# Two attention layers on eight cores: the product with V split into two blocks two iterations apart, q/k projected in sixes and taken from PSUM

## The chip, the cores and the metric

One Trainium2 chip, eight cores. Each core takes one image of the batch and runs the whole program on it; nothing passes between cores. The time is that of the slowest core, in device microseconds. Before the change it was 545.4 us (median of 3 runs, 545.4 to 546.52).

## The reference, cut to what matters

Two layers of the same form, on x of shape (8, 512, 32, 32), that is 512 channels and T = 1024 positions for each image, float32, with 8 heads of 64 channels:

```python
xn = group_norm(x, 32 groups) * w + b
q, k, v = conv1x1(xn, wq, wk, wv) + biases
attn = softmax(q^T k / sqrt(64))         # per head, 1024 x 1024
x = x + conv1x1(attn v^T, wp) + bp
```

## The kernel before, in words

**Precision.** A float32 operand is split into a high part that TensorE takes exactly (fp32r) and the rest. The q/k/v and output projections sum three products (`TERMS`: high x high, high x low, low x high). The scores need two matmuls for each 512 columns, since q and k parts are stacked over 128 rows. Of the transposed probabilities, six of eight key tiles (`KP`) go through PSUM and are split into `probs_t` (fp32r) and `probs_t_low` (f16); the other two (`KD`) are split by GpSimd into a `pair` of f16 tiles that a DMA transposes.

**The main loop.** For each layer n, iteration g runs over 64 blocks of 128 queries (head h = g // 8) and three more (LAG = 3). In iteration g, TensorE transposes the probabilities of block g-3 (`transpose`, T below, line 937), computes the scores of block g (`scores`, S, line 920), three matmuls of the q/k projection of a later head (`project_qk`, line 857; four such pieces make one half head, number i), and in every fourth iteration (g % 4 == 2) the whole product with V of four blocks (`probs_v(k)`, lines 956 to 971): six full matmuls with `probs_t`, two with the pair, six and four half-width ones with the low parts.

**The other engines in iteration g.** ScalarE (ACT): two copies `probs_high` (line 537) of the transposed tiles, the exponential `exp` (line 526), the q/k outputs `qk_out` (line 482: PSUM to `qk_full`) and `qk_high` (line 493: `qk_full` to the high part), and every fourth iteration `copy_out` and `out_high`. VectorE (DVE): two `probs_low` (line 731), `row_inverse` (line 725), `row_max` (line 719), `out_sum`, the low parts of the weights (line 743). GpSimd (POOL): `qk_low` (line 402), `normalise` (line 375), `split_pair` (lines 387, 390), `split_out` (line 415). The SP queue issues every DMA of the loop: `put_qk` (two DMAs into `k_lh`, three into `q_parts`), weight loads, and one transposing DMA for each block (`flip_pair`).

**What sets the order.** Every engine runs its instructions in the order in which they are written; semaphores join them. The order is written by hand: `COPY_AT`, `SUM_AT`, `SPLIT_OUT_AT`, `SPLIT_AT`, `OUT_PIECE_AT` give the iteration of a step, and `exp_early` puts the exponential of an iteration with g % 4 == 2 ahead of the next iteration. Waits that matter below: T(g) waits for the low parts of T(g-1), since both use the two banks `ps_t`; S(g) waits for exp(g-2), since the scores have two buffers; exp(g) waits for `row_max(g)`, and on VectorE `row_max(g)` stands behind `row_inverse(g-1)`, which waits for exp(g-1); `probs_high` of every fourth block waits for the product with V before, since `probs_t` has one buffer; the first score block of a head waits for `put_qk`.

**Around the loop.** Ahead of it lie group norm, the projection of v, and q/k of head 0; `weight_low(n, 0)`, the low part of head 1's q/k weights, is made on GpSimd. Pieces of the output projection stand in the last iterations, the rest behind the loop, and behind the product for the last four blocks.

Of the kernel before, what the change touches and what calls it, by code (L numbers as in the profile page):

```python
# [18 lines left out]
P = 128  # L19
# [17 lines left out]
PIECE = 3  # L37
K_PUTS, Q_PUTS = 2 * 16, 3 * 16
# [24 lines left out]
OUT_PIECE_AT = {55: (0, 0), 56: (0, 1), 57: (0, 2), 59: (1, 0), 60: (1, 1), 61: (1, 2)}  # L63
PARTIAL_AT = 58
# [15 lines left out]
def attention_blocks(nc, x, weights, small, consts, out):  # L80
    ctx = ExitStack()
    with ctx:
# [15 lines left out]
        qk_full = sb("qk_full", [P, HALF])  # L98
# [7 lines left out]
        probs_t = sb("probs_t", [P, KP, HALF], F32R)  # L106
        probs_t_low = sb("probs_t_low", [P, KP, HALF], F16)
# [22 lines left out]
        g_neg_scale = sb("g_neg_scale", [P, CT])  # L130
# [38 lines left out]
        s_qkfull = sem("s_qkfull")  # L169
# [22 lines left out]
        s_plow = sem("s_plow")  # L192
        s_pv = sem("s_pv")
# [49 lines left out]

        def units_done(n, i):

            return UNITS * n + AHEAD + i + 1

        def qk_piece(g):


            i, lo = 2 + (g + 2) // 4, PIECE * ((g + 2) % 4)
            return (i, lo, lo + PIECE) if i < 2 * HEADS else None

        def exp_early(g):

            return 6 <= g < G and g % 4 == 2
# [4 lines left out]
        def _(sp):  # L261
# [36 lines left out]
            def flip_pair(n, g):  # L298
# [3 lines left out]
                if NG * n + k >= 2:  # L302

                    sp.wait_ge(s_pv, NG * n + k - 1)
# [3 lines left out]
            for n in range(N):  # L308
# [24 lines left out]
        def _(pool):  # L333
# [36 lines left out]
            for n in range(N):  # L370
# [28 lines left out]
                def qk_low(i):  # L399

                    pool.wait_ge(s_qkhigh, 16 * n + i + 1)
                    nc.gpsimd.tensor_tensor(qk_part[:, 1, :], qk_full[:, :], qk_part[:, 0, :].bitcast(F32),  # L402
                                            ALU.subtract).then_inc(s_qklow, 1)

# [14 lines left out]
                qk_low(0)  # L419
                v_last(0)  # L420
                v_last(1)
                qk_low(1)
                weight_low(n, 0)
                for g in range(G + LAG):
                    if qk_piece(g - 1) and qk_piece(g - 1)[2] == 3 * CT:
                        qk_low(qk_piece(g - 1)[0])
                    if 1 <= g <= G:
                        normalise(g - 1)
                        split_pair(g - 1)
                    if g in SPLIT_OUT_AT:  # L430
                        split_out(SPLIT_OUT_AT[g], s_ptwo, G * n + g)
# [13 lines left out]
        def _(act):  # L445
# [8 lines left out]
            def weight_high(n, i):  # L454
# [4 lines left out]
                nc.scalar.activation(unit_parts(i)[:, 0, :], raw[:, s, :], ACT.Copy).then_inc(s_whigh, 1)  # L459
# [15 lines left out]
            for n in range(N):  # L475
                def qk_out(i):

                    act.wait_ge(s_qk, 16 * n + i + 1)
                    if i:

                        act.wait_ge(s_qklow, 16 * n + i)
                    nc.scalar.activation(qk_full[:, :], qk_bank(i), ACT.Identity, bias=qk_shift[:, n, i // 2:i // 2 + 1],  # L482
                                         scale=qk_scale[:, :]).then_inc(s_qkfull, 1)

                def qk_high(i):

                    act.wait_ge(s_qkfull, 16 * n + i + 1)
# [5 lines left out]
                    nc.scalar.activation(qk_part[:, 0, :], qk_full[:, :], ACT.Copy).then_inc(s_qkhigh, 1)  # L493
# [36 lines left out]
                def probs_high(g, b):  # L530

                    act.wait_ge(s_trans, 2 * G * n + 2 * g + b + 1)
                    if g % 4 == 0 and b == 0 and g:

                        act.wait_ge(s_pv, NG * n + g // 4)
                    q = P * (g % 4)
                    nc.scalar.activation(probs_t[:, KB * b:KB * b + KB, q:q + P],  # L537
# [23 lines left out]
                qk_out(0)  # L561
                qk_high(0)
                v_one(0)
                qk_out(1)
# [10 lines left out]
                for g in range(G + LAG):  # L575
                    qt, h = g % QT, g // QT
                    if g >= LAG:
                        probs_high(g - LAG, 0)
                        probs_high(g - LAG, 1)
                    if qk_piece(g - 1) and qk_piece(g - 1)[2] == 3 * CT:  # L580
                        qk_high(qk_piece(g - 1)[0])
                    if 1 <= g <= G and not exp_early(g - 1):
                        exp(g - 1)
                    if qk_piece(g) and qk_piece(g)[2] == 3 * CT:
                        qk_out(qk_piece(g)[0])
                    if g in COPY_AT:
                        copy_out(COPY_AT[g])
                    if exp_early(g):
                        exp(g)
                    if g in SUM_AT:  # L590
                        out_high(SUM_AT[g])
# [15 lines left out]
        def _(dve):  # L607
# [43 lines left out]
            def gn_low(m, ct, *parts):  # L651

                for part in parts or (0, 1):
# [5 lines left out]

            nc.vector.memset(minus_half[:, :], -0.5).then_inc(s_half, 1)  # L660
# [13 lines left out]
            dve.wait_ge(s_whigh, 1)  # L674
            nc.vector.tensor_tensor(unit_parts(FIRST_NEXT)[:, 1, :], raw[:, FIRST_NEXT % RAW, :],
                                    unit_parts(FIRST_NEXT)[:, 0, :].bitcast(F32), ALU.subtract).then_inc(s_wlow, 1)
# [21 lines left out]
            for n in range(N):  # L698
# [28 lines left out]
                def probs_low(g, b):  # L727
# [3 lines left out]
                    nc.vector.tensor_tensor(probs_t_low[:, KB * b:KB * b + KB, q:q + P],  # L731
                                            ps_t[:, b, 0:P * KB].rearrange("p (k q) -> p k q", k=KB),
                                            probs_t[:, KB * b:KB * b + KB, q:q + P].bitcast(F32),
                                            ALU.subtract).then_inc(s_plow, 1)

                def weight_low(i):

                    dve.wait_ge(s_whigh, units_done(n, i))
# [400 lines left out]
```

## Time and profile before

| | before |
|---|---|
| median of 3 runs | 545.4 us |
| the profiled execution: its own time | 544.47 us |
| its span on the slowest core (core 4) | 542.5 us |
| spans of the eight cores | 538.8 to 542.5 us |
| mean granted TensorE clock, all cores | 0.996 to 1.000 |
| busy: TensorE matmul, weight load | 504.6 us (93%), 374.7 us (69%) |
| busy: VectorE, ScalarE, GpSimd | 382.7, 382.5, 407.8 us |

The span is what lies between the first and the last instruction of the slowest core; the execution's own time is 2 us more. In the rows, L12 is line 12 of the kernel, "PE" is TensorE, and a row of the timeline gives start, duration, engine, line, operation, output<-input, shapes and how many instructions were merged. Matmuls are pipelined, so the cost of a block of them is read from its start to the start of the next block.

### The profile page before, as it was taken

The page shows a single profiled execution, that of the slowest core. Times are in us where ns is not written, and L with a number is a line of the kernel's source. Part 1 is how long each engine was busy: PE and PEld are TensorE (multiplying, and loading weights), DVE is VectorE, ACT ScalarE, POOL GpSimd, SP SyncE. Part 2 cuts the span into 40 slices and gives each one's busy share as a digit, 9 for nine tenths or more (in the row PEclk, how much of TensorE's full clock was granted, in tenths as well). Part 3 has the DMA queues.
Part 4 walks back from the last instruction along what each step waited for, and adds up shares of the span by engine and source line. Part 5 has one row for each costly group of instructions (what it writes and reads, how often), then busy time and mean ns, then how long its engine had stood idle before and what let it go on. Part 6 is the DMA issues. An engine that isn't in the chain of part 4 may idle for free.

```text
span 542.5 us, 8506 instructions; the slowest of 8 cores (538.8 to 542.5 us)
## 1 busy us (share of the span) xinstructions
PE 504.6 (93%) x2656; PEld 374.7 (69%) x2656; DVE 382.7 (71%) x692; ACT 382.5 (70%) x721; POOL 407.8 (75%) x490
## 2 busy tenths in 40 slices
PE   1999899999999999999989989999999999999997
PEld 1777677767666767677668867776766666676675
DVE  3844777777777777886483377777777787778743
ACT  2366788788878888876224587888888878888730
POOL 1654978888888888888353377888888888888830
PEclk9999999999999999999989999999999999999999
DMA  7044747556565765631000747655575565455214
GB/s 235 28 84 131 128 100 123 108 122 126 123 121 114 126 122 119 121 60 39 11 0 14 201 87 118 103 121 100 119 133 103 112 106 100 97 98 97 48 29 148
DMA packets 91292, 55.26 MB, mean 102 GB/s; under 512 B 73072, under 2 KB 73200, under 8 KB 91248
## 3 DMA queue, kind: packets, MB, share of 16 engines
q1 hardware_dynamic: 90816, 54.29, 49.8%
q8 instruction: 22, 0.36, 0.3%
q10 hardware_dynamic: 432, 0.42, 0.3%
q14 instruction: 22, 0.18, 0.1%
HBM read 10.65 MB, written 2.10 MB: 23 GB/s over the span
## 4 chain that ended last, share of the span: by engine, by line
PE 48%; POOL 23%; DVE 13%; ACT 7%; issue 5%; DMA 2%; POOLq 0%; SPq 0%; ACTq 0%
POOL probs L375 8%; PE ps_s L920 8%; PE ps_t L937 8%; PE ps_qk L857 6%; PE ps_s L1010 5%; POOL pair L390 5%; PE ps_pv L956 5%; PE ps_s L868 4%; DVE probs_t_low L731 4%; PE ps_s L896 3%; POOL pair L387 3%; DVE neg_max L719 3%; PE ps_pv L967 3%; ACT probs L526 3%; POOL va L415 3%
## 5 line engine op out<-in xcount | busy, mean ns | idle before, releaser
L526 ACT ACTIVATE probs<-ps_s,neg_max 128x1024 f32<-128x1024 f32 x128 | 143.1, 1118 | 51.5 <-DVE neg_max L719 50.1
L375 POOL TENSOR_SCALAR probs<-probs,row_inv 128x1024 f32<-128x1024 f32 x128 | 144.3, 1127 | 34.6 <-DVE row_inv L725 25.8
L719 DVE TENSOR_REDUCE neg_max<-ps_s 128x1 f32<-128x1024 f32 x128 | 154.5, 1207 | 0.0
L920 PE MATMUL ps_s<-k_lh,q_parts 128*128 128x512 f32 x512 | 149.4, 413 | 4.5 <-issue 4.0
L731 DVE TENSOR_TENSOR probs_t_low<-ps_t,probs_t 128x384 f16<-128x384 f32 x256 | 130.2, 550 | 17.8 <-ACT probs_t L537 15.1
L537 ACT ACTIVATE probs_t<-ps_t 128x384 fp32r<-128x384 f32 x256 | 111.2, 488 | 26.4 <-PE ps_t L937 25.3
L937 PE MATMUL ps_t<-cst,probs 128*128 128x128 f32 x768 | 109.5, 278 | 11.9 <-DVE probs_t_low L731 10.9
L937 PEld LDWEIGHTS ps_t<-cst,probs 128*128 128x128 f32 x768 | 86.2, 140 | 48.1 <-issue 31.9
L920 PEld LDWEIGHTS ps_s<-k_lh,q_parts 128*128 128x128 f32 x512 | 86.9, 189 | 20.0 <-issue 7.1
L857 PE MATMUL ps_qk<-xn,wqk 128*128 128x512 f32 x336 | 95.0, 393 | 0.0
L390 POOL TENSOR_TENSOR pair<-probs,pair 128x256 f16<-128x256 f32 x128 | 86.5, 676 | 10.7
L725 DVE RECIPROCAL row_inv<-row_sum 128x1 f32<-128x1 f32 x128 | 20.9, 163 | 78.6 <-ACT probs L526 78.0
L857 PEld LDWEIGHTS ps_qk<-xn,wqk 128*128 128x128 f32 x336 | 62.9, 188 | 14.7 <-ACT qk_full L482 0.6
L387 POOL TENSOR_SCALAR pair<-probs 128x256 f16<-128x256 f32 x128 | 58.9, 460 | 11.2
L415 POOL TENSOR_TENSOR va<-head_out,va 64x512 fp32r<-64x512 f32 x32 | 40.7, 1273 | 17.5 <-ACT va L557 15.2
L956 PE MATMUL ps_pv<-probs_t,va 128*128 128x512 f32 x192 | 49.1, 391 | 0.0
L402 POOL TENSOR_TENSOR qk_part<-qk_full,qk_part 128x512 fp32r<-128x512 f32 x32 | 40.8, 1276 | 8.1 <-ACT qk_part L493 6.2
L956 PEld LDWEIGHTS ps_pv<-probs_t,va 128*128 128x128 f32 x192 | 35.9, 188 | 8.5 <-issue 0.6
L1010 PE MATMUL ps_s<-va,wvp 128*128 128x512 f32 x150 | 38.3, 401 | 1.3 <-POOL va L415 1.0
L451 ACT ACTIVATE xn<-xin,g_shift,g_scale 128x512 fp32r<-128x512 f32 x16 | 12.2, 807 | 30.6 <-DVE g_shift L648 30.6
L1010 PEld LDWEIGHTS ps_s<-va,wvp 128*128 128x128 f32 x150 | 27.0, 188 | 8.9 <-POOL va L415 1.8
L548 ACT ACTIVATE head_half<-ps_pv,par 64x512 f32<-64x512 f32 x32 | 22.0, 687 | 9.8 <-PE ps_pv L971 9.1
(72 smaller groups left out, 520.8 us busy)
## 6 DMA issues: line engine op xcount, KB each, us to landing
k_lh<-qk_part SPq DMA_DIRECT2D x64, 128.0 KB, 2.3
q_parts<-qk_part SPq DMA_DIRECT2D x32, 256.0 KB, 3.1
q_parts<-qk_part SPq DMA_DIRECT2D x64, 128.0 KB, 3.2
raw<-weights SPq DMA_DIRECT2D x31, 256.0 KB, 2.9
pair_t<-pair SPq DMA_TRANSPOSE x128, 2.5
out<-xin SPq DMA_DIRECT2D x8, 256.0 KB, 2.1
xin<-x SPq DMA_DIRECT2D x3, 512.0 KB, 9.8
xin<-x SPq DMA_DIRECT2D x2, 256.0 KB, 5.5
```

What stands on the lines that cost most here:

```text
L375: nc.gpsimd.tensor_scalar(probs[:, s, :], probs[:, s, :], row_inv[:, g % 4:g % 4 + 1], PROB_SCALE, ALU.mult, ALU.mult).then_inc(s_norm, 1)
L387: nc.gpsimd.tensor_scalar(pair[:, s, 0, :], probs[:, s, 0:CD], 1.0, 1.0, ALU.mult, ALU.mult).then_inc(s_pone, 1)
L390: nc.gpsimd.tensor_tensor(pair[:, s, 1, :], probs[:, s, 0:CD], pair[:, s, 0, :], ALU.subtract).then_inc(s_ptwo, 1)
L526: nc.scalar.activation(probs[:, g % LAG, :].rearrange("p (b n) -> p b n", b=2), ps_s[:, b:b + 2, :], ACT.Exp, bias=neg_max[:, g % 4:g % 4 ...
L537: nc.scalar.activation(probs_t[:, KB * b:KB * b + KB, q:q + P], ps_t[:, b, 0:P * KB].rearrange("p (k q) -> p k q", k=KB), ACT.Copy).then_i ...
L719: nc.vector.reduce_max(neg_max[:, g % 4:g % 4 + 1], ps_s[:, b:b + 2, :], AX.XY, negate=True).then_inc(s_max, 1)
L731: nc.vector.tensor_tensor(probs_t_low[:, KB * b:KB * b + KB, q:q + P], ps_t[:, b, 0:P * KB].rearrange("p (k q) -> p k q", k=KB), probs_t[: ...
L857: last = nc.tensor.matmul(ps_qk[:, :], wqk[:, h % 2, w, P * (j % CT):P * (j % CT) + P], xn[:, v, j % CT, HALF * k:HALF * k + HALF], start= ...
L920: last = nc.tensor.matmul(ps_s[:, b + k, :], q_parts[:, w, s, P * qt:P * qt + P], k_lh[:, s, HALF * k:HALF * k + HALF], start=w == 0, stop ...
L937: last = nc.tensor.transpose(ps_t[:, b, P * k:P * k + P], probs[:, g % LAG, P * c:P * c + P], ident)
L956: nc.tensor.matmul(ps_pv[:, :], v_view[:, h, kt, :], probs_t[:, kt, :], start=kt == 0, stop=False)
L1010: mm = nc.tensor.matmul(bank, wvp[:, o, w, P * ct:P * ct + P], a_view[:, ct, v, HALF * k:HALF * k + HALF], start=i in firsts, stop=i in lasts)
```

## The change

- `probs_v` becomes `probs_v_low(k)` at g = 4k + 8 (half-width products, then the pair) and `probs_v_high(k)` at g = 4k + 10 (the six full matmuls). For the last blocks, high(14) stands at g = 64, and both parts of 15 behind the loop. `probs_t` and `probs_t_low` get two buffers, so `probs_high` waits for the product of two before. The pair's DMAs wait for the low part only (`s_pvlow`).
- The q/k projection stands in pieces of six matmuls, in the iterations with g % 4 == 3 and 1 (the very first in g = 0).
- `qk_out` and `qk_full` are gone: ScalarE writes the high part from PSUM with the bias (`qk_high`), and VectorE the low part from PSUM (`qk_low`, before on GpSimd). The factor 1/8 of q goes into the weights, whose split takes two instructions on each engine for a q/k unit.
- `weight_low(n, 0)` moves from GpSimd to VectorE. `exp_early` is gone: exp(g-1) stands in iteration g always. `copy_out` stands ahead of `probs_high`, `out_sum` ahead of `probs_low`. `put_qk` moves one block earlier in the SP queue (g % 4 == 0 in place of 1). Pieces of the output projection move by up to two iterations. `g_neg_scale` takes `g_dev`'s memory.

```diff
+QK_PIECE = 6
+QK_FROM = (-1, 1)
+QK_PUT = 0
-COPY_AT = {4 * k + 7: k for k in range(NG - 1)}
-SUM_AT = {4 * k + 8: k for k in range(NG - 1)}
-SPLIT_OUT_AT = {4 * k + (9 if k < NG - 2 else 8): k for k in range(NG - 1)}
+PV_LOW_AT = {4 * k + 8: k for k in range(NG - 1)}
+PV_HIGH_AT = {4 * k + 10: k for k in range(NG - 2)} | {G: NG - 2}
+COPY_AT = {g + 1: k for g, k in PV_HIGH_AT.items()}
+SPLIT_OUT_AT = {g + 1: k for g, k in COPY_AT.items()}
...
-OUT_PIECE_AT = {55: (0, 0), 56: (0, 1), 57: (0, 2), 59: (1, 0), 60: (1, 1), 61: (1, 2)}
-PARTIAL_AT = 58
+OUT_PIECE_AT = {55: (0, 0), 57: (0, 1), 58: (0, 2), 61: (1, 0), 62: (1, 1), 63: (1, 2)}
+PARTIAL_AT = 59
...
-        probs_t = sb("probs_t", [P, KP, HALF], F32R)
-        probs_t_low = sb("probs_t_low", [P, KP, HALF], F16)
+        probs_t = sb("probs_t", [P, 2, KP, HALF], F32R)
+        probs_t_low = sb("probs_t_low", [P, 2, KP, HALF], F16)
...
-                    sp.wait_ge(s_pv, NG * n + k - 1)
+                    sp.wait_ge(s_pvlow, NG * n + k - 1)
...
-                    i = g // 4 + 2
-                    if g % 4 == 1 and i < 2 * HEADS:
+                    i = (g - QK_PUT) // 4 + 2
+                    if g % 4 == QK_PUT % 4 and 2 <= i < 2 * HEADS:
                         put_qk(n, i // 2, i % 2)
...
                 def qk_high(i):
-                    act.wait_ge(s_qkfull, 16 * n + i + 1)
+                    act.wait_ge(s_qk, 16 * n + i + 1)
...
-                    nc.scalar.activation(qk_part[:, 0, :], qk_full[:, :], ACT.Copy).then_inc(s_qkhigh, 1)
+                    nc.scalar.activation(qk_part[:, 0, :], qk_bank(i), ACT.Identity,
+                                         bias=qk_shift[:, n, i // 2:i // 2 + 1]).then_inc(s_qkhigh, 1)
...
-                    if g % 4 == 0 and b == 0 and g:
-                        act.wait_ge(s_pv, NG * n + g // 4)
+                    if g % 4 == 0 and b == 0 and NG * n + g // 4 >= 2:
+                        act.wait_ge(s_pv, NG * n + g // 4 - 1)
...
+            def weight_low(n, i):
+                dve.wait_ge(s_whigh, units_done(n, i))
...
+                if USES[i][0] == "qk":
+                    nc.vector.scalar_tensor_tensor(q_or_k(low, 0), q_or_k(raw_i, 0), SCALE, q_or_k(high, 0), ALU.mult,
+                                                   ALU.subtract)
+                    nc.vector.tensor_tensor(q_or_k(low, 1), q_or_k(raw_i, 1), q_or_k(high, 1), ALU.subtract).then_inc(s_wlow, 1)
...
+                def qk_low(i):
+                    dve.wait_ge(s_qkhigh, 16 * n + i + 1)
+                    nc.vector.scalar_tensor_tensor(qk_part[:, 1, :], qk_bank(i), qk_shift[:, n, i // 2:i // 2 + 1],
+                                                   qk_part[:, 0, :].bitcast(F32), ALU.add, ALU.subtract).then_inc(s_qklow, 1)
...
                 for g in range(G + LAG):
+                    if qk_piece(g - 1) and qk_piece(g - 1)[2] == 3 * CT:
+                        qk_low(qk_piece(g - 1)[0])
+                    if g in COPY_AT:
+                        out_sum(COPY_AT[g])
                     if g >= LAG:
                         probs_low(g - LAG, 0)
                         probs_low(g - LAG, 1)
-                    if g in SUM_AT:
-                        out_sum(SUM_AT[g])
-                    if 1 <= g <= G and not exp_early(g - 1):
+                    if 1 <= g <= G:
                         row_inverse(g - 1)
                     if g < G:
                         row_max(g)
-                    if exp_early(g):
-                        row_inverse(g)
...
-                        pe.wait_ge(s_qkfull, 16 * n + i)
+                        pe.wait_ge(s_qklow, 16 * n + i)
...
-                    if g >= 6 and g % 4 == 2:
-                        probs_v((g - 6) // 4)
+                    if g in PV_LOW_AT:
+                        probs_v_low(PV_LOW_AT[g])
+                    if g in PV_HIGH_AT:
+                        probs_v_high(PV_HIGH_AT[g])
+                probs_v_low(NG - 1)
+                probs_v_high(NG - 1)
```

## Rows read from the trace of the kernel before

**Rows 1.** Busy time by engine (with instructions), clock, DMA in a stretch of layer 0

```profile
100.00:150.00 50.00, 48.11 (x269) 35.27 (x268) 38.71 (x68) 41.09 (x80) 44.42 (x54) 1.00 0.58 115
```

**Rows 2.** Timeline of TensorE, one product with V and the iteration behind it

```profile
102.54 1.53 PE L956 MATMUL ps_pv<-probs_t,va 128*128 128x512 f32 x6
103.91 0.61 PE L961 MATMUL ps_pv<-pair_t,v_two 128*128 128x512 f16 x2
...
105.65 0.87 PE L937 MATMUL ps_t<-cst,probs 128*128 128x128 f32 x6
106.28 1.17 PE L920 MATMUL ps_s<-k_lh,q_parts 128*128 128x512 f32 x4
107.28 0.85 PE L857 MATMUL ps_qk<-xn,wqk 128*128 128x512 f32 x3
107.97 0.82 PE L937 MATMUL ps_t<-cst,probs 128*128 128x128 f32 x6
108.54 1.18 PE L920 MATMUL ps_s<-k_lh,q_parts 128*128 128x512 f32 x4
```

**Rows 3.** Timeline of TensorE: S(7) and S(51) of layer 0, then of layer 1

```profile
67.75 1.17 PE L920 MATMUL ps_s<-k_lh,q_parts 128*128 128x512 f32 x4
...
212.31 1.17 PE L920 MATMUL ps_s<-k_lh,q_parts 128*128 128x512 f32 x4
...
330.86 1.17 PE L920 MATMUL ps_s<-k_lh,q_parts 128*128 128x512 f32 x4
...
475.26 1.17 PE L920 MATMUL ps_s<-k_lh,q_parts 128*128 128x512 f32 x4
```

**Rows 4.** Waits by pair over the span: total, times, longest

```profile
PE ps_t L937 <- DVE probs_t_low L731: 10.9, 20, 1.1
...
PE ps_s L920 <- issue: 4.0, 13, 0.6
```

**Rows 5.** Timeline of VectorE and ScalarE: one round of maximum, exponential, reciprocal

```profile
64.82 1.20 DVE L719 TENSOR_REDUCE neg_max<-ps_s 128x1 f32<-128x1024 f32 x1
...
66.12 1.12 ACT L526 ACTIVATE probs<-ps_s,neg_max 128x1024 f32<-128x1024 f32 x1 [1.41 <-DVE neg_max L719]
...
67.36 0.17 DVE L725 RECIPROCAL row_inv<-row_sum 128x1 f32<-128x1 f32 x1 [1.33 <-ACT probs L526]
```

**Rows 6.** Instructions by line and shape: busy us, mean ns, idle before and releaser

```profile
L731 DVE TENSOR_TENSOR probs_t_low<-ps_t,probs_t 128x384 f16<-128x384 f32 x256 | 130.2, 550 | 17.8 <-ACT probs_t L537 15.1
L537 ACT ACTIVATE probs_t<-ps_t 128x384 fp32r<-128x384 f32 x256 | 111.2, 488 | 26.4 <-PE ps_t L937 25.3
...
L402 POOL TENSOR_TENSOR qk_part<-qk_full,qk_part 128x512 fp32r<-128x512 f32 x32 | 40.8, 1276 | 8.1 <-ACT qk_part L493 6.2
...
L482 ACT ACTIVATE qk_full<-ps_qk,qk_shift,qk_scale 128x512 f32<-128x512 f32 x30 | 23.3, 778 | 3.5 <-PE ps_qk L896 2.9 <-PE ps_qk L857 0.6
...
L743 DVE TENSOR_TENSOR wqk<-raw,wqk 128x512 fp32r<-128x512 f32 x13 | 10.3, 796 | 0.2
...
L761 DVE SCALAR_TENSOR_TENSOR xin<-ps_s,par,xin 128x512 f32<-128x512 f32 x14 | 10.2, 745 | 18.2 <-PE ps_s L1010 18.2
```

**Rows 7.** Timeline of the SP queue: one put of q and k

```profile
106.18 1.10 SPq L270 DMA_DIRECT2D k_lh<-qk_part  x2
107.72 2.10 SPq L274 DMA_DIRECT2D q_parts<-qk_part  x3
```

**Rows 8.** DMA issues by tile: count, KB each, median us to landing

```profile
k_lh<-qk_part SPq DMA_DIRECT2D x64, 128.0 KB, 2.3
```

**Rows 9.** Timeline of the loop's start in layer 0

```profile
45.96 1.07 PE L920 MATMUL ps_s<-k_lh,q_parts 128*128 128x512 f32 x4
...
46.86 2.20 PE L857 MATMUL ps_qk<-xn,wqk 128*128 128x512 f32 x9
47.27 0.69 DVE L712 TENSOR_TENSOR va<-ps_s,va 128x512 fp32r<-128x512 f32 x1 [2.03 <-ACT va L512]
```

**Rows 10.** Timeline of TensorE: first matmul behind the last product of layer 0

```profile
262.61 0.98 PE L1010 MATMUL ps_s<-va,wvp 128*128 128x512 f32 x3
```

More of the change, by code:

```diff
@@ L248, in qk_piece @@
         def qk_piece(g):
[L251 to L256, printed above, removed]
+            for piece, since in enumerate(QK_FROM):
+                i = 2 + (g - since) // 4
+                if (g - since) % 4 == 0 and 2 <= i < 2 * HEADS:
+                    return i, QK_PIECE * piece, QK_PIECE * piece + QK_PIECE
         block = ctx.enter_context(nc.Block())
@@ L417, in split_out @@
                     pool.wait_ge(s_o, NG * n + k + 1)
[L419 to L423, printed above, removed]
+                for t in range(KD):
+                    v_last(t)
                 for g in range(G + LAG):
-                    if qk_piece(g - 1) and qk_piece(g - 1)[2] == 3 * CT:
-                        qk_low(qk_piece(g - 1)[0])
                     if 1 <= g <= G:
@@ L475, in _, with qk_high @@
             for n in range(N):
-                def qk_out(i):
+                def qk_high(i):
                     act.wait_ge(s_qk, 16 * n + i + 1)
[L479 to L485, printed above, removed]
-                    act.wait_ge(s_qkfull, 16 * n + i + 1)
                     if i:
@@ L576, in _ @@
                     qt, h = g % QT, g // QT
+                    if g in COPY_AT:
+                        copy_out(COPY_AT[g])
                     if g >= LAG:
@@ L579, in _ @@
                         probs_high(g - LAG, 1)
-                    if qk_piece(g - 1) and qk_piece(g - 1)[2] == 3 * CT:
-                        qk_high(qk_piece(g - 1)[0])
-                    if 1 <= g <= G and not exp_early(g - 1):
+                    if 1 <= g <= G:
                         exp(g - 1)
                     if qk_piece(g) and qk_piece(g)[2] == 3 * CT:
-                        qk_out(qk_piece(g)[0])
+                        qk_high(qk_piece(g)[0])
                     if g in COPY_AT:
-                        copy_out(COPY_AT[g])
-                    if exp_early(g):
-                        exp(g)
-                    if g in SUM_AT:
-                        out_high(SUM_AT[g])
+                        out_high(COPY_AT[g])
                     if g in SPLIT_AT and (n < N - 1 or SPLIT_AT[g] < FIRST_NEXT):
@@ L762, in add_residual @@
                                                    out_tile(j), ALU.add, ALU.add).then_inc(s_y, 1)
+                qk_low(0)
                 for t in range(KD):
                     v_minus_one(t)
-                for t in range(KD, QT):
+                for t in range(KD, 4):
                     v_low(t)
+                qk_low(1)
+                for t in range(max(4, KD), QT):
+                    v_low(t)
+                weight_low(n, 0)
                 for g in range(G + LAG):
+                    if qk_piece(g - 1) and qk_piece(g - 1)[2] == 3 * CT:
+                        qk_low(qk_piece(g - 1)[0])
+                    if g in COPY_AT:
+                        out_sum(COPY_AT[g])
                     if g >= LAG:
@@ L771, in _ @@
                         probs_low(g - LAG, 1)
-                    if g in SUM_AT:
-                        out_sum(SUM_AT[g])
-                    if 1 <= g <= G and not exp_early(g - 1):
+                    if 1 <= g <= G:
                         row_inverse(g - 1)
@@ L951, in probs_v @@
                         pe.wait_ge(s_osum, NG * n + k)
-                    for b in range(2):
-                        pe.wait_ge(s_phigh, 2 * G * n + 8 * k + 7 + b)
-                        for kt in range(KB * b, KB * b + KB):
-                            nc.tensor.matmul(ps_pv[:, :], v_view[:, h, kt, :], probs_t[:, kt, :], start=kt == 0, stop=False)
+                    pe.wait_ge(s_plow, 2 * G * n + 8 * k + 8)
+                    for kt in range(KP):
+                        r = slice(CH * (kt % 2), CH * (kt % 2) + CH)
+                        nc.tensor.matmul(ps_pv[r, :], v_short[:, h, kt, :], probs_t_low[:, k % 2, kt, :], start=kt < 2,
+                                         stop=False)
                     for j in range(4):
```

80 lines of the change are left out of this document (39 added, 41 removed).

## The prediction

> **What bounds the kernel now.** I read the busy times by stretch first. In the middle of layer 0 TensorE is busy 96% of the time at a granted clock of 1.00, its 2.4 GHz level, and the other engines 77 to 89% [rows 1]. A busy matmul row includes the drain of its pipeline, so I went to TensorE's timeline next and read each block from its start to the start of the next. Scores take 1.00 us, a piece of three projection matmuls 0.69, transposes 0.57 behind a projection piece and 0.63 behind a product with V, the six full matmuls of the product 1.37, and its rest 1.74, together 3.11 [rows 2]. Four iterations are then 4 x (1.00 + 0.69) + 3 x 0.57 + 0.63 + 3.11 = 12.21 us of back-to-back work. What they really take: from S(7) to S(51) lie eleven such groups, 144.56 us in layer 0 and 144.40 in layer 1, or 13.14 us each [rows 3]. TensorE therefore stands still for 0.93 us in each group.
>
> Where it stands still is in the view of waits: mostly T waiting for `probs_low`, and a smaller one, thirteen times, of the scores that begin a head, with no releaser named [rows 4]. I take the latter for `put_qk`, as it comes only at new heads. Why T waits follows from the round maximum, exponential, reciprocal: 64.82 to 66.12 to 67.36 and back, 1.30 + 1.24 + 0.08 = 2.62 us, which cannot be shortened, since each waits for the one before [rows 5]. An iteration without a product takes TensorE 2.26 us, less than this round; one with it takes 5.4. In the long one the others run dry, in the short ones they cannot follow, and the 0.93 us is what is left over. So the bound is neither TensorE's work nor the round alone (4 x 2.62 = 10.5), but that the work lies unevenly.
>
> The Trainium skill ("Trainium Kernel Development and Optimization", Performance Expectations) says that matmul busy time is a bad measure of nearness to the limit and that the weight-load share is a good one. By it TensorE, with weight loads busy 71% of this stretch, would have much to spare. The rows decide otherwise: six 512-column matmuls take 1.37 us, 0.228 each, against 0.213 for 512 columns at 2.4 GHz, with no wait in between.
>
> **The change, part by part.**
>
> *TensorE's order.* The work of a group is the same, with two transposes behind projections and two behind products: 4 x 1.00 + 2 x 1.38 + 2 x 0.57 + 2 x 0.63 + 3.11 = 12.27 us. Its iterations become 0.6 + 1.0 + (1.74, 1.38, 1.37, 1.38), that is 3.3, 3.0, 3.0 and 3.0, each longer than the 2.62 of the round. If nothing else holds it, TensorE sets the pace: 13.14 - 12.27 = 0.87 us a group, 11 groups, two layers: **-19.1 us**.
>
> *What the other engines do in 12.27 us.* In 13.14 us they are busy 10.2 (VectorE), 10.8 (ScalarE), 11.7 (GpSimd) [rows 1]. GpSimd loses `qk_low`, 1.28 [rows 6]: 10.4. ScalarE loses one of its two q/k outputs: below 10.8. VectorE gains `qk_low`; its nearest row, the same operation of 128x512 with a PSUM operand and a pointer, took 0.745 [rows 6]: 10.9. The bounds for it are the 0.69 of a plain difference from PSUM [rows 9] and the 1.28 it took on GpSimd. All stay over 1 us below 12.27.
>
> *The new wait on VectorE.* `qk_low` stands first in its iteration and waits for ScalarE's `qk_high`, which waits for the end of the six. Behind it queue `probs_low`, `row_inverse` and `row_max`, and T waits for `probs_low`. From the end of the six: 0.2 of drain (an estimate: the last row of a block ends that much behind the next block's start), 0.78 for `qk_high`, 0.75, then 0.55 for the first `probs_low` [rows 6]: 2.3 us. TensorE's iteration in between lasts 3.0, so it is hidden by 0.7. The cover is gone if ScalarE comes to `qk_high` late.
>
> *`copy_out` and `out_sum` ahead of `probs_high` and `probs_low`.* They start when the full matmuls end, while T runs (0.6), so they delay `probs_high` by some 0.4 us. S(g) waits for exp(g-2): two iterations, 6.1 us, hold two rounds, 5.2, so 0.9 is left and the delay is hidden.
>
> *Second buffers.* `probs_high` of block 4k waits for the product k-2, which ends before that block's T; the DMA into `pair_t` for its low part, which stands ahead of the first DMA that needs it. The product starts two iterations later, so the transposing DMAs have 6 us more. Nothing on the path.
>
> *SP queue.* `put_qk` passes one `flip_pair`: 1.10 + 2.10 us of issuing [rows 7] stand in front of it. That DMA is now read 6 us later; hidden. The put leaves when `qk_low` is done, 1.7 us behind the six; before, it left at 106.18, 3.6 us behind the piece that ended at 102.54 [rows 2, 7]. Landing takes 2.3 [rows 8], and the next head's S comes two iterations and a T, 6.5 us, behind the six, so the small wait of the scores goes. It is part of the 0.93 already.
>
> *Weights in two instructions.* Half a row each; from 0.80 for a whole one [rows 6] between 0.40 and 0.80 for a half. I take 0.45, nearer the half: 0.1 us more for each of some eleven units, beside other work. At the loop's start it is not hidden: `weight_low(n, 0)` now stands on VectorE behind the last low part of v, which begins at 47.27 and takes 0.69 [rows 9], and in front of `row_max(0)`. Its end, 0.9 later at about 48.9, releases the first six, which could go at 46.86 before: 2.0 us. The first maximum comes 0.9 later, and `qk_high` (0.78) and `qk_low` (0.75) stand before exp(1) and `row_inverse(1)`. The loop starts on the round's pace, so these add up, less what the lighter first iterations give back: I take **+2.6 us** a layer, between 0.9 (only the first maximum counts) and 4.4 (all four).
>
> *The end of the loop.* From S(51) to the first matmul behind the last product lie 50.3 us [rows 3, 10]. TensorE's work in it: 13 scores, 15 transposes, 54 matmuls of projections, four products, some 13.0 + 8.8 + 12.4 + 12.4 = 46.6, so 3.7 us idle for the same reason as above. Iterations 52 to 63 after the change average 2.8, with single ones of 1.6 and 2.3: I leave 1.2 of idle: **-2.5 us** a layer, between 0 and -3.7. The chain behind product 15 (`copy_out`, `out_sum`, `out_high`, `split_out`) stays as it was.
>
> *At nothing:* the second memory uses of `g_dev`, the smaller scratch size (every DMA is issued from SP or ACT queues), and q/k of head 0, whose parts come some 1 us sooner while v's projection keeps TensorE busy.
>
> *Sum:* -19.1 + 5.2 - 5.0 = -18.9 us. Against the profiled execution's 544.47 this gives **525.6**, and I say 526, as its time is 0.2% below the 545.4 median of the runs.
>
> **The rivals.**
>
> *Half of it stays (0.14).* ScalarE reaches `qk_high` late: exp of the same iteration, 1.24, starts only when the six end. The chain is 3.5 us against 3.0, T waits 0.5, a group takes 12.75: 22 x 0.39 = 8.6 us gained, ends as above: 536. For it: VectorE would stand at 10.9 of 12.27 us, 89%, with in-order waits. Against: T (0.6) and the two copies (0.75) are done 1.6 us before the six end, and exp can start then if its maximum is there.
>
> *Slower (0.10).* The same place, but `probs_high` (0.75) also stands behind the lag, so that both precede `qk_high`: 2.3 + 1.24 + 0.75 = 4.25, T waits 1.3 in each group, 13.6 a group: 22 x 0.43 = +9.5, to 554. It decides from 3.9 us of chain on (12.27 + 0.9 = the old 13.14). For it: in the trace of before VectorE's waits for the exponential are long. Against: those waits come in the 5.4 us iteration, which goes.
>
> *The change does not do what it says (0.05).* The idle time is not from unevenness but from jitter in the round; it moves to other places, a group keeps its 13.1 us: 544.5.
>
> *The rule of the weight loads (0.01).* TensorE gives way and VectorE's 10.9 becomes the pace: 22 x 2.24 = 49 us, to 495. The Trainium skill's sentence above would have it so. The back-to-back rows [rows 2] speak against it.
>
> **How the numbers follow.** The forecast has 0.70: 526, its own range 519 to 532 from the bounds of start (-3.4 to +3.6), end (-2.4 to +5) and 0.1 us either way on a group (2.2), which do not fall together. With half of it the range reaches to 537, and 518 to 537 holds some 0.8. A change under 0.2%, 1.1 us, is about what a measurement of this kernel cannot tell from none. Faster: 0.70 + 0.14 + 0.01 = 0.85; same 0.05; slower 0.10.
>
> **What would show it.** From S(7) to S(51) 135 us per layer in place of 144.5; no wait of T for `probs_low` in the middle of the loop; iterations of 3.0 to 3.3 us without a short one. The start to S(7) shows its step: the first projection matmul at 3 us behind S(0) in place of 0.9. Wrong would be: VectorE waiting for `qk_high` with T waiting behind it; the maximum trailing the scores by more each iteration; or a granted clock below 1.00 in the loop.

## The result, and the profile after

The changed kernel takes 526.22 us (median of 4 runs, 525.12 to 526.52), the kernel before 545.4 in runs beside it: 0.964 of it, with a 95% interval of 0.962 to 0.966. The prediction was 526.0, with a range of 518 to 537. The execution shown below took 526.52 us, with a span of 524.6 on its slowest core, core 4 as in the profile of before. One kernel of the experiments (GpSimd relieved in the order of before) has two runs only, as two disturbed ones are left out.

The middle of layer 0, by engine as in [rows 1]:

```profile
100.00:150.00 50.00, 50.00 (x290) 38.80 (x289) 44.91 (x80) 42.98 (x85) 42.14 (x54) 1.00 0.60 124
```

TensorE went from 48.11 to 50.00 busy of 50.00 us, with 290 matmuls in the stretch and not 269. The clock is still 1.00. VectorE rose from 38.71 to 44.91, as it does more in each iteration and more iterations fit in; GpSimd fell from 44.42 to 42.14 although more iterations fit in.

TensorE's timeline of one group of four iterations, for [rows 2]:

```profile
100.26 1.17 PE L920 MATMUL ps_s<-k_lh,q_parts 128*128 128x512 f32 x4
101.26 1.54 PE L857 MATMUL ps_qk<-xn,wqk 128*128 128x512 f32 x6
102.64 0.82 PE L937 MATMUL ps_t<-cst,probs 128*128 128x128 f32 x6
103.21 1.17 PE L920 MATMUL ps_s<-k_lh,q_parts 128*128 128x512 f32 x4
104.21 1.54 PE L977 MATMUL ps_pv<-probs_t,va 128*128 128x512 f32 x6
105.59 0.81 PE L937 MATMUL ps_t<-cst,probs 128*128 128x128 f32 x6
106.16 1.17 PE L920 MATMUL ps_s<-k_lh,q_parts 128*128 128x512 f32 x4
107.17 1.54 PE L857 MATMUL ps_qk<-xn,wqk 128*128 128x512 f32 x6
108.54 0.82 PE L937 MATMUL ps_t<-cst,probs 128*128 128x128 f32 x6
109.12 1.17 PE L920 MATMUL ps_s<-k_lh,q_parts 128*128 128x512 f32 x4
...
112.43 1.17 PE L920 MATMUL ps_s<-k_lh,q_parts 128*128 128x512 f32 x4
```

Read from score to score: 2.95, 2.95, 2.96 and 3.31 us. No row has a wait beside it, and each block starts where the one before ends. A T behind a full product takes 0.57 us, not the 0.63 of before.

The marks of the two layers, for [rows 3, 9, 10] (first score of the loop, S(7), S(51), first matmul behind the last product):

```profile
49.25 1.07 PE L920 MATMUL ps_s<-k_lh,q_parts 128*128 128x512 f32 x4
...
69.21 1.18 PE L920 MATMUL ps_s<-k_lh,q_parts 128*128 128x512 f32 x4
...
203.55 1.17 PE L920 MATMUL ps_s<-k_lh,q_parts 128*128 128x512 f32 x4
...
257.00 0.85 PE L1016 MATMUL ps_s<-va,wvp 128*128 128x512 f32 x3
...
321.72 1.18 PE L920 MATMUL ps_s<-k_lh,q_parts 128*128 128x512 f32 x4
...
455.65 1.17 PE L920 MATMUL ps_s<-k_lh,q_parts 128*128 128x512 f32 x4
```

From S(7) to S(51) are 134.34 and 133.93 us, where they were 144.56 and 144.40. The waits, for [rows 4]:

```profile
PE ps_t L937 <- DVE probs_t_low L730: 3.8, 8, 0.9
POOL pair L392 <- DMA pair_t<-pair: 3.7, 6, 0.9
...
PE ps_qk L857 <- DVE wqk L657: 3.3, 2, 1.7
...
PE ps_s L920 <- issue: 0.2, 1, 0.2
```

T's wait for `probs_low` fell from 10.9 us in 20 to 3.8 in 8, and these 8 lie in iterations 5 to 7 and 60 of the two loops. The wait of the scores with no releaser fell from 4.0 us in 13 to a single one of 0.2. New are two waits of the first six for the low part of the weights, and GpSimd's waits for the transposing DMAs.

The whole sum, against the marks of before: the loops' middle gave 10.22 + 10.47 = 20.7 us. The start, from S(0) to S(7), takes 19.96 us in both layers; before it was 21.79, of which a whole product (3.11) and three projection matmuls (0.69) have moved behind S(7), so 19.96 - 17.99 = 1.97 us a layer is lost. The end, from S(51) to the first matmul behind the last product, takes 53.45 us in layer 0 and 52.59 in layer 1 (to 508.24); before it was 50.30 and 50.78, and 3.80 of moved work came in, so it gained 0.65 and 1.99. Together -20.7 + 3.9 - 2.6 = -19.4, and the medians differ by 19.2. The span differs by 17.9 because layer 0 began 3.3 us later on this core (S(0) at 49.25 in place of 45.96: its input landed later, the statistics of the last part starting at 25.74 in place of 22.82; over the eight cores S(0) lies between 44.2 and 47.2 before, 45.7 and 49.3 after), and the passage between the layers (from the first matmul behind the last product to S(0) of layer 1) took 44.8 in place of 46.5. The stretch of that passage, by engine as in [rows 1], first before, then after:

```profile
262.61:309.09 46.48, 43.64 (x190) 35.10 (x188) 25.35 (x60) 20.38 (x33) 21.27 (x22) 0.96 0.23 57
```

```profile
257.00:301.76 44.76, 41.93 (x188) 33.79 (x187) 26.90 (x62) 19.14 (x32) 17.82 (x19) 1.00 0.23 60
```

The difference is the granted clock, 0.96 in place of 1.00 in the mean: before, it is 0.50, its 1.2 GHz level, from 281.11 to 284.11, behind two microseconds (278.61 to 280.61) in which TensorE was busy for 0.7; after, it stays at 1.00 behind two (273.00 to 275.00) in which TensorE was busy for 0.6. In both profiles seven of the eight cores have the fall and 46.3 to 46.5 us, and one has 1.00 and 44.8 or 44.9; after the change that one happens to be core 4. So I do not count the passage to the change.

### The profile page after: what moved, and what is told of

Read it like the earlier page. It is cut to its first block, busy times and chain, and to the rows that moved or that the text cites. A ratio compares the mean times of both kernels' runs of the same rounds, so it can differ in the third digit from the quotient of the medians.

```text
span 524.5 us, 8474 instructions; the slowest of 8 cores (521.4 to 524.6 us)
## 1 busy us (share of the span) xinstructions
PE 494.7 (94%) x2656; PEld 379.2 (72%) x2656; DVE 402.8 (77%) x742; ACT 366.5 (70%) x705; POOL 360.6 (69%) x456
## 4 chain that ended last, share of the span: by engine, by line
PE 81%; DVE 7%; ACT 4%; POOL 3%; DMA 2%; issue 2%; SPq 1%; POOLq 0%; ACTq 0%
PE ps_s L920 19%; PE ps_t L937 14%; PE ps_qk L857 13%; PE ps_pv L977 8%; PE ps_s L1016 5%; PE ps_pv L956 4%; PE ps_s L868 4%; PE ps_s L896 4%; PE ps_pv L967 3%; PE ps_pv L962 2%; DVE neg_max L718 2%; ACT probs L518 2%; DMA xin<-x 1%; PE ps_qk L1016 1%; POOL probs L357 1%
## 5 line engine op out<-in xcount | busy, mean ns | idle before, releaser
L937 PEld LDWEIGHTS ps_t<-cst,probs 128*128 128x128 f32 x768 | 90.2, 140 | 26.7 <-issue 5.7
L937 PE MATMUL ps_t<-cst,probs 128*128 128x128 f32 x768 | 105.8, 273 | 3.8 <-DVE probs_t_low L730 3.6
L857 PE MATMUL ps_qk<-xn,wqk 128*128 128x512 f32 x336 | 86.3, 392 | 3.3 <-DVE wqk L657 3.3
L392 POOL TENSOR_SCALAR pair<-probs 128x256 f16<-128x256 f32 x128 | 54.4, 425 | 15.4 <-DMA pair_t<-pair 4.8
L484 ACT ACTIVATE qk_part<-ps_qk,qk_shift 128x512 fp32r<-128x512 f32 x30 | 20.6, 688 | 22.0 <-PE ps_qk L857 19.0
L445 ACT ACTIVATE xn<-xin,g_shift,g_scale 128x512 fp32r<-128x512 f32 x16 | 12.2, 806 | 33.1 <-DVE g_shift L634 33.1
```

The source lines that it names most:

```text
L392: nc.gpsimd.tensor_scalar(pair[:, s, 0, :], probs[:, s, 0:CD], 1.0, 1.0, ALU.mult, ALU.mult).then_inc(s_pone, 1)
L857: last = nc.tensor.matmul(ps_qk[:, :], wqk[:, h % 2, w, P * (j % CT):P * (j % CT) + P], xn[:, v, j % CT, HALF * k:HALF * k + HALF], start= ...
L937: last = nc.tensor.transpose(ps_t[:, b, P * k:P * k + P], probs[:, g % LAG, P * c:P * c + P], ident)
```

## Experiments

The theory to test: TensorE's iterations were uneven, and as the long ones could not repay what the short ones lost on the round of 2.62 us, making all longer than the round was the gain. The main rival: GpSimd was what held the kernel, and taking `qk_low` from it was the gain. "Group" below is (S(51) - S(7)) / 11: 13.14 us before, 12.21 after.

### Sixes back to threes

```diff
-QK_PIECE = 6
-QK_FROM = (-1, 1)
+QK_PIECE = 3
+QK_FROM = (-2, -1, 0, 1)
```

> The changed kernel with q and k projected three products an iteration again, in all four iterations; the product with V stays in two blocks. Iterations of TensorE's work: 1.00 + 0.69 + 0.6 = 2.26 twice and 1.74 or 1.37 more twice, that is 2.26, 4.0, 2.26, 3.6 in place of 3.3, 3.0, 3.0, 3.0; the sum of a group is the same 12.2 us, and GpSimd is as light as in the changed kernel. Theory (the gain came from iterations that are all longer than the round of 2.62): the two short ones miss 0.36 each, up to 0.72 a group, of which the long ones may give some back: S(7) to S(51) 134 to 142 us, time 526 to 542, and T waits for probs_low again. Rival (the gain came from GpSimd, relieved of qk_low): 134 us and 526 to 527, as the changed kernel.

552.49 us, 1.012 [1.010, 1.014] of before: all of the gain gone, and more. The group is 13.38. TensorE's timeline of one group:

```profile
104.40 1.17 PE L920 MATMUL ps_s<-k_lh,q_parts 128*128 128x512 f32 x4
106.08 0.97 PE L857 MATMUL ps_qk<-xn,wqk 128*128 128x512 f32 x3 [0.52 <-DVE qk_part L738]
...
108.84 1.17 PE L920 MATMUL ps_s<-k_lh,q_parts 128*128 128x512 f32 x4
...
110.61 0.92 PE L937 MATMUL ps_t<-cst,probs 128*128 128x128 f32 x6
111.42 1.16 PE L920 MATMUL ps_s<-k_lh,q_parts 128*128 128x512 f32 x4
```

Of the two short iterations of a group one behaves as the theory says: 2.58 us in place of 2.26, T starting late at 110.61. The other takes 2.27, so it loses nothing. And this is not the larger part. The first piece of each projection waits for `qk_low`, and the iteration from 104.40 to 108.84 takes 4.44 where its work is 3.63. Over the span:

```profile
PE ps_qk L857 <- DVE qk_part L738: 14.6, 26, 0.7
```

Both parts of q and k now read one PSUM bank (the buffer into which TensorE sums a projection) until `qk_low` is done; with threes in all four iterations the bank is written again one iteration later, with sixes it has a whole iteration of rest. My bound of 542 left that out. As most of the loss is this new wait, the kernel does not decide between the theory and the rival.

### The product in one block

```diff
-PV_LOW_AT = {4 * k + 8: k for k in range(NG - 1)}
 PV_HIGH_AT = {4 * k + 10: k for k in range(NG - 2)} | {G: NG - 2}
+PV_LOW_AT = PV_HIGH_AT
```

> The changed kernel with the product with V in one block again, all of it at the place of its second half; q and k stay in sixes. Iterations of TensorE's work: 1.57, 2.95, 4.7, 2.95. Theory (evenness): the short one misses 1.05 of the round, so up to 1.05 a group, 22 groups, +23; as there is only one short one a group and it stands between longer ones, some is absorbed: 530 to 549, S(7) to S(51) 136 to 145 us. Rival (GpSimd's relief): as the changed kernel, 526 to 527.

553.37 us, 1.014 [1.012, 1.016] of before; the group is 13.16, within the theory's 136 to 145 us for the eleven. TensorE's short iteration and the one behind it:

```profile
109.06 1.17 PE L920 MATMUL ps_s<-k_lh,q_parts 128*128 128x512 f32 x4
110.46 0.92 PE L937 MATMUL ps_t<-cst,probs 128*128 128x128 f32 x6 [0.23 <-DVE probs_t_low L730]
111.38 1.21 PE L920 MATMUL ps_s<-k_lh,q_parts 128*128 128x512 f32 x4
...
114.16 0.92 PE L937 MATMUL ps_t<-cst,probs 128*128 128x128 f32 x6 [0.18 <-DVE probs_t_low L730]
```

1.57 us of work took 2.32 (109.06 to 111.38), and the next iteration lost another 0.5 on its T. Here no projection waits for its bank, and GpSimd has only the changed kernel's work, so the rival's 526 to 527 is out: the unevenness alone takes the 0.95 back. The time came out above my 549 because the end of the loop suffers too: S(51) to S(63) takes 40.6 us in layer 0, against 36.9.

### The order of before, q/k parts from PSUM

```diff
-                    nc.scalar.activation(qk_full[:, :], qk_bank(i), ...
-                    nc.scalar.activation(qk_part[:, 0, :], qk_full[:, :], ACT.Copy)
+                    nc.scalar.activation(qk_part[:, 0, :], qk_bank(i), ...
-                    nc.gpsimd.tensor_tensor(qk_part[:, 1, :], qk_full[:, :], ...
+                    nc.vector.scalar_tensor_tensor(qk_part[:, 1, :], qk_bank(i), ...
```

> The kernel before with the third part of the change alone: both parts of q and k straight from PSUM (ScalarE the high one, VectorE the low one), GpSimd without qk_low, ScalarE without its second output; TensorE's order and the single buffers as before. Theory (evenness): TensorE's iterations stay 2.26 three times and 5.4, the round stays 2.62, so S(7) to S(51) stays within 3 us of 144.5 and the time at 541 to 549 (the loop's start loses its 2 us a layer here too). Rival (the chain of before ran over GpSimd, and relieving it was the gain): S(7) to S(51) 135 to 138 us, time 526 to 533.

567.93 us, 1.039 [1.037, 1.041] of before: 22 us slower, a miss for both. The group is 14.08. The wait that neither theory had:

```profile
PE ps_qk L858 <- DVE qk_part L737: 16.0, 26, 0.8
```

It is the bank again: 26 first pieces stand up to 0.8 us for VectorE's `qk_low`, while before they waited only for ScalarE's copy to `qk_full`. T's waits for `probs_low` rose too, from 10.9 us to 17.4. So this part of the change, done alone, does harm, and the kernel does not tell whether GpSimd mattered. The Trainium skill ("Perfetto Trace Analysis", Optimization Strategy) says that a gap that repeats on the engine that should be saturated can mean too little SBUF or PSUM for the next tile. The trace agrees in these two kernels: 26 waits each, 14.6 and 16.0 us in sum, on one bank.

### GpSimd's old load in the changed order

Nothing but GpSimd's load: its `split_out` twice for 12 of 16 products of a layer.

```diff
+                    if k < 12:
+                        nc.gpsimd.tensor_tensor(a_view[r, h // 2, 1, cols], head_out[r, :],
+                                                a_view[r, h // 2, 0, cols].bitcast(F32), ...
                     nc.gpsimd.tensor_tensor(a_view[r, h // 2, 1, cols], head_out[r, :], ...
```

> The changed kernel with GpSimd's load of before: it does the low part of a head's output (64x512, 1.28 us) twice for 12 of the 16 products of a layer, the same work that qk_low was for it (1.28 us once a group). Nothing is left out. Theory (evenness): GpSimd has 10.3 of 12.2 us in a group and gets 11.6, still less than TensorE, so the group keeps its 12.2 us: 526 to 528. Rival (GpSimd's relief was the gain): normalise and the pairs come 1.28 later in each group and T waits again, S(7) to S(51) back to 140 to 145 us: 538 to 546.

540.34 us, 0.989 [0.986, 0.992] of before: 14 us of the gain gone, where I expected at most 2. The group is 12.69. The stretch of [rows 1], one of T's rows, and GpSimd's timeline:

```profile
100.00:150.00 50.00, 48.76 (x277) 36.61 (x277) 44.55 (x78) 40.99 (x81) 45.18 (x56) 1.00 0.60 120
```

```profile
117.67 0.87 PE L942 MATMUL ps_t<-cst,probs 128*128 128x128 f32 x6 [0.30 <-POOL probs L381]
```

```profile
101.04 1.28 POOL L416 TENSOR_TENSOR va<-head_out,va 64x512 fp32r<-64x512 f32 x1
102.39 1.29 POOL L419 TENSOR_TENSOR va<-head_out,va 64x512 fp32r<-64x512 f32 x1
103.78 1.13 POOL L381 TENSOR_SCALAR probs<-probs,row_inv 128x1024 f32<-128x1024 f32 x1
105.00 0.40 POOL L393 TENSOR_SCALAR pair<-probs 128x256 f16<-128x256 f32 x1
105.48 0.67 POOL L396 TENSOR_TENSOR pair<-probs,pair 128x256 f16<-128x256 f32 x1
...
113.73 1.28 POOL L416 TENSOR_TENSOR va<-head_out,va 64x512 fp32r<-64x512 f32 x1
```

From 101.04 to 113.73 are 12.69 us without one wait: GpSimd has become the bound, and T waits for `normalise`. It is busy 45.18 of 50 us, 90%, and yet full, since behind each instruction about 0.08 us pass that no row counts (105.00 + 0.40, next at 105.48). The 14 instructions of this group add up to 11.46 us, so their gaps are 1.2. Each of them stands behind a semaphore wait in the program, mostly for the one just before it; how much of the gap is that wait was not tried. The Trainium skill ("Perfetto Trace Analysis", Identifying the Most-Contended Engine) takes the occupancy of GpSimd as a fair measure of how near it is to its limit. The trace differs by these gaps: at 90% there was nothing left.

### GpSimd relieved in the order of before

`qk_low` on VectorE, behind both `probs_low` of its iteration and still from `qk_full`, so that the bank is free as early as before.

```diff
-                    nc.gpsimd.tensor_tensor(qk_part[:, 1, :], qk_full[:, :], ...
+                    nc.vector.tensor_tensor(qk_part[:, 1, :], qk_full[:, :], ...
```

> The kernel before with qk_low moved from GpSimd to VectorE in the loop, behind both probs_low of its iteration, still reading qk_full; TensorE's order, both outputs of ScalarE and all buffers as before. GpSimd's own work in a group falls from 12.7 us back to back (its timeline shows 0.41 us idle in 13.1) to 11.4; VectorE gains 0.7. Theory A (uneven iterations alone set the 13.14 us of before): a group stays within 0.1 of 13.14, 543 to 548. Theory B (GpSimd, back to back at 12.7 us, set it): a group falls to 12.3 to 12.6, 530 to 537. Both together would give a fall of less than 0.3 us a group, 539 to 544. Unevenness with VectorE later in its round: slower, up to 553.

543.1 and 543.3 us in two runs, against 545.85: some 0.5% faster, too few runs for an interval. The group is 13.04. The stretch of [rows 1] and T's wait:

```profile
100.00:150.00 50.00, 48.28 (x270) 35.30 (x269) 42.38 (x72) 41.09 (x80) 41.74 (x51) 1.00 0.57 116
```

```profile
PE ps_t L943 <- DVE probs_t_low L729: 12.9, 22, 0.7
```

GpSimd has 2.7 us less to do in 50, and TensorE's idle time hardly moves; T waits for `probs_low` somewhat more than before (12.9 us for 10.9). By place in the group, the mean of layer 0's iteration right behind the product fell from 2.53 us to 2.27, but the third behind it rose from 2.85 to 3.05. That third one is where all of T's named waits of this stretch lie, and VectorE has 0.7 us more to do. So the 0.1 is what the move of `qk_low` is worth as a whole; what GpSimd's load alone cost was not separated from what VectorE's new work took back. With the kernel above, this is the whole square, in us a group: neither part 13.14, the move alone 13.04, the even order alone 12.69, both 12.21. Its third corner is a stand-in: GpSimd has another instruction of the same length there, and VectorE keeps `qk_low`. The order is what paid, and GpSimd, 0.45 us below the old pace, would have been the next bound: the relief, worth 0.1 by itself, is worth 0.48 once the order is even.

### How much cover qk_low has

ScalarE's high output of q and k repeated once or twice ahead of the real one, into the place of the low part.

```diff
+                    nc.scalar.activation(qk_part[:, 1, :], qk_bank(i), ...
                     nc.scalar.activation(qk_part[:, 0, :], qk_bank(i), ...
```

> The same with the high output done twice: qk_high ends 0.7 us later. Theory of the prediction: the margin of 0.7 to 0.8 just takes it, a group stays at 12.2 to 12.3 us, time 526 to 529, with T at the edge of a wait for probs_low (under 0.2 each). If the margin were smaller, say 0.4, a group would take 12.5 and the time 533.

> The changed kernel with ScalarE's high output of q and k done three times (the first two go to the place of the low part, which VectorE then overwrites), so that qk_high ends 1.4 us later and qk_low with it. Nothing is left out. Theory of the prediction (from the end of a six to probs_low there are 2.3 us under an iteration of 3.0, margin 0.7 to 0.8; beyond it T waits): T waits about 0.6 us for probs_low in each group, a group takes 12.7 to 12.9, time 536 to 542. Rival (the margin is larger, as buffers on the other engines take it up): a group within 0.1 of 12.2, 526 to 529. Rival (ScalarE's own load decides: 10 us of 12.2 plus 1.4): between the two, with ScalarE without idle time.

In the changed kernel, the chain behind a six that ends at 102.64, for [rows 6]:

```profile
102.84 0.69 ACT L484 ACTIVATE qk_part<-ps_qk,qk_shift 128x512 fp32r<-128x512 f32 x1 [0.66 <-PE ps_qk L857]
```

```profile
103.56 0.75 DVE L738 SCALAR_TENSOR_TENSOR qk_part<-ps_qk,qk_shift,qk_part 128x512 fp32r<-128x512 f32 x1
104.22 1.01 DVE L730 TENSOR_TENSOR probs_t_low<-ps_t,probs_t 128x384 f16<-128x384 f32 x2
```

Half of that last row, 0.55, ends at 104.77, and T starts at 105.59: 0.8 us of cover. Twice moved the start of the real output by 0.58 and gave 532.58 us, 0.974 [0.969, 0.979] of before, with groups of 12.32 and 12.43 (the second holds a single wait of 1.07 for GpSimd): worse than the 529 that I allowed. The iteration with the cover stayed at 2.97, as it should. What I had not counted is the one behind it, which takes 3.22 in half of the groups, in the timeline with `probs_low` late behind `out_sum`, and the start of the loop, 20.83 and 20.52 us to S(7) in place of 19.96. The slower half are the groups in which `out_sum` handles an odd head, whose result goes to rows 64 to 127: there `probs_low` starts 1.84 us behind the score and not 1.61. Thrice moved it by 1.31 and gave 551.59, 1.010 [1.007, 1.014] of before, with groups of 13.04:

```profile
119.42 1.53 PE L983 MATMUL ps_pv<-probs_t,va 128*128 128x512 f32 x6
121.43 0.92 PE L943 MATMUL ps_t<-cst,probs 128*128 128x128 f32 x6 [0.48 <-DVE probs_t_low L736]
122.11 1.18 PE L926 MATMUL ps_s<-k_lh,q_parts 128*128 128x512 f32 x4
```

Now T stands in each group where the prediction said it would, and the iteration takes 3.69, 0.74 more; with the 0.25 that the one behind it loses in half of the groups that is the 0.83 a group, and with the start it is all of the gain. ScalarE still waits 0.66 us for the end of the six before its first output in this group, so its load is not the cause. The rival "slower" of the prediction was thus a real one: 1.3 us more on this chain is enough, where the prediction wanted 1.6 (3.9 in place of 2.3).

### The start and the end of the loop

In the start of layer 0, TensorE's and VectorE's timeline of the changed kernel, for [rows 9]:

```profile
51.98 1.66 PE L857 MATMUL ps_qk<-xn,wqk 128*128 128x512 f32 x6 [1.66 <-DVE wqk L657]
```

```profile
50.57 0.69 DVE L711 TENSOR_TENSOR va<-ps_s,va 128x512 fp32r<-128x512 f32 x1 [2.03 <-ACT va L504]
51.18 0.41 DVE L655 SCALAR_TENSOR_TENSOR wqk<-raw,wqk 128x256 fp32r<-128x256 f32 x1
51.51 0.42 DVE L657 TENSOR_TENSOR wqk<-raw,wqk 128x256 fp32r<-128x256 f32 x1
```

VectorE stands 2.03 us for the last part of v with the split of the weights queued behind, and the first six waits for that.

```diff
-                for t in range(max(4, KD), QT):
+                for t in range(max(4, KD), QT - 1):
                     v_low(t)
                 weight_low(n, 0)
+                v_low(QT - 1)
```

> The changed kernel with weight_low(n, 0) ahead of the last low part of v on VectorE, so that the first six wait less. Theory (the first six stand 1.7 to 2.1 us for the low part of the weights, and the loop is bound by TensorE from there): that wait falls by 0.6 to 0.9 a layer, and S(0) to S(7) from 19.96 to 19.1 to 19.4 us: 524.5 to 525.5. Rival (the first rounds bound the start, not the six): S(0) to S(7) within 0.2 of 19.96, 526 to 526.5.

522.28 us, 0.956 [0.955, 0.958] of before, more than expected. VectorE of this kernel:

```profile
45.70 0.42 DVE L655 SCALAR_TENSOR_TENSOR wqk<-raw,wqk 128x256 fp32r<-128x256 f32 x1
...
47.81 0.69 DVE L711 TENSOR_TENSOR va<-ps_s,va 128x512 fp32r<-128x512 f32 x1 [1.35 <-ACT va L504]
```

The split falls into the idle time ahead of v. The six's wait is gone whole, not just the 0.69 of one instruction that I had priced, and the first maximum comes 0.66 sooner: S(0) to S(7) is 18.47 us in both layers, 1.49 less, so 3.0 of the 3.9 measured.

In the end of layer 0, the third early piece of the output projection waits (TensorE, then GpSimd of the changed kernel):

```profile
225.87 0.96 PE L1016 MATMUL ps_qk<-va,wvp 128*128 128x512 f32 x3 [0.74 <-POOL va L414]
```

```profile
223.30 0.41 POOL L392 TENSOR_SCALAR pair<-probs 128x256 f16<-128x256 f32 x1 [0.94 <-DMA pair_t<-pair]
...
224.54 1.28 POOL L414 TENSOR_TENSOR va<-head_out,va 64x512 fp32r<-64x512 f32 x1
```

GpSimd waits 0.94 for a transposing DMA to free `pair`, so `split_out` ends late; iteration 58 takes 4.67 us, and 3.84 in layer 1, where that DMA was in time.

```diff
-OUT_PIECE_AT = {55: (0, 0), 57: (0, 1), 58: (0, 2), 61: (1, 0), 62: (1, 1), 63: (1, 2)}
-PARTIAL_AT = 59
+OUT_PIECE_AT = {55: (0, 0), 57: (0, 1), 59: (0, 2), 61: (1, 0), 62: (1, 1), 63: (1, 2)}
+PARTIAL_AT = 60
```

> The changed kernel with the third early piece of the output projection one iteration later (g = 59 in place of 58; its sum at 60). In the changed kernel it waited 0.74 us in layer 0 for a head's low part and made iteration 58 the longest, with 59 at 1.57 us of work. Theory (unevenness at the loop's end costs): S(51) to the first matmul behind the last product falls by 0.5 to 1.2 us in layer 0 and 0 to 0.5 in layer 1: 525 to 526. Rival (other waits hold the end): no change, 526 to 526.5.

523.44 us, 0.959 [0.958, 0.961] of before. S(51) to S(63) fell from 36.88 to 35.55 in layer 0 and from 36.05 to 35.42 in layer 1, 2.0 us in all, a little above the theory's range.

> Both of the small moves together: the low part of the first weights ahead of the last low part of v, and the third early piece of the output projection at g = 59. If both work as their theories say, their gains add up: 523 to 525; if neither does, 526 to 526.5.

520.14 us, 0.953 [0.952, 0.955] of before: below both kernels, and below the expected 523. S(0) to S(7) is 18.48 and 18.47, S(51) to S(63) 35.41 and 35.43; together 5.1 us less than in the changed kernel, where the medians differ by 6.1. The passage between the layers can hold the rest: it takes 44.7 to 44.8 us at a clock of 1.00 on all eight cores of this run, 1.6 less than on seven cores of the changed kernel. Why the clock stays up here was not tried.

## Why the prediction was right, and where it was off

- **The steady group** was its main term and its mechanism holds: 12.27 predicted, 12.21 and 12.18 measured, -20.7 us in place of -19.1. The small rest is T behind a product, 0.57 and not 0.63. What a single iteration does is less simple than the text had it: before, the three short ones behind a product took 2.53, 2.27 and 2.85 us in the mean of layer 0, and a group from 12.2 to 14.0. A short iteration can thus run ahead of the round of 2.62 without loss; only the three together (7.65, three rounds are 7.86) follow it. Of the 10.2 us that layer 0's middle lost, the view of waits names 4.0 for T behind `probs_low` and 1.7 for others; for the rest it names none. Order alone and relief alone were separated by two kernels; the rivals "nothing moves" and "half of it stays" did not come true.
- **The other engines "over 1 us below 12.27"** is a step that was wrong, without cost here. It counted busy rows alone. GpSimd's group in the kernel of before is 12.7 us long with its gaps, so without its relief the order would have stopped at 12.69. With the relief, less 1.28 and one gap, it is an estimated 11.3, some 0.9 below TensorE's pace. Parts that I treated as one sum only give their sum together.
- **The new wait on VectorE** was sized at 0.7 of cover and has 0.8. The two doses show that the wait of T comes where and when it was said to, but also that a second T, behind `out_sum`, has less cover than the one I looked at.
- **qk_low from PSUM** was costed by its duration on VectorE alone. That it holds the one bank longer was not in the working; in the order of sixes it costs nothing, in threes 0.5 to 0.8 us a group.
- **The start of the loop** was mis-sized: +2.6 a layer, 1.97 measured, in its bounds. That the first six stands for the weights was right (first six 2.73 us behind S(0), 3 predicted).
- **The end of the loop** was mis-sized: -2.5 a layer, -0.65 and -1.99 measured. The 1.2 us of idle time that I left did not hold the wait for `pair`'s DMA, which the text did not foresee.
- **Small waits:** that of the scores at a new head is gone but for 0.2 us; the put of k leaves at 104.34, 1.7 us behind the six, as worked out.
- **The rule of the weight loads** had 0.01 and did not decide. The Trainium skill ("Trainium Kernel Development and Optimization", Performance Expectations) names the weight-load share, beside the share of peak arithmetic, as a good measure of nearness to the limit; it stands at 38.80 of 50 us here, 78%, while the order of TensorE's blocks has no gap left.

Over both layers the middle came out 1.6 us better than predicted, the start 1.3 better and the end 2.4 worse. These nearly cancel, and a part of the close hit is that.

## What to carry to other kernels

Look at the length of each iteration of the pacing engine, not at its mean: if several in a row are together shorter than as many of the round trips that feed it, lengthen those by moving work out of the long ones, and check in the timeline, gaps between instructions included, which engine is full at the new pace. A result that is read straight from PSUM by two engines in turn holds its bank longer, so give the bank an iteration of rest in the same change. On an in-order queue, an instruction whose inputs are ready belongs ahead of one that will wait.

## What the runs showed of the hardware that was not expected

GpSimd left about 0.08 us between one instruction and the next, each behind a semaphore wait, so that 90% of busy time was all it could do in this order. A T that had to wait takes longer than one in a run without gaps: 0.68 us to the next score (121.43 to 122.11) against 0.57 (105.59 to 106.16). The passage between the layers takes 44.7 to 44.9 us where the granted clock stays at 1.00 and 46.3 to 46.5 where it falls, on each of the 24 cores of the profiles before, after and with both small moves. On core 4 TensorE had stood nearly idle for two microseconds in both passages, and the clock fell in one; why not in the other stays open.
